# Conditioned linear-attention block on eight cores: tiles 8 to 15 of z turned by DMA in place of PE and ACT

## The chip, the cores and the metric

The kernel runs on all 8 cores of one Trainium2 chip. Each core computes a quarter of the tokens of one of the two sequences, and no core waits for another. The metric is the device time of the slowest core in microseconds (us).

## What is computed

x is 2 x 2048 tokens of 512 columns. The reference, cut to what matters:

```
xn = layer_norm(x, norm_g, norm_b)
q, k, v = xn @ Wq + bq, xn @ Wk + bk, xn @ Wv + bv      # 16 heads of 32
q = softmax(q, over the 32 of a head)
k = softmax(k, over the 2048 tokens)
ctx = einsum('bnhd,bnhl->bhdl', k, v)
y = einsum('bnhd,bhdl->bnhl', q, ctx)
scale, shift = split(silu(cond) @ emb_W + emb_b)
h = layer_norm(y, sn_g, sn_b) * (1 + scale) + shift
out = x + cond * (silu(h) @ out_W + out_b)
```

The softmax of k runs over all tokens of a sequence. So each core computes k for all 2048 tokens of its sequence, and q and the output only for its own 512.

## The kernel before, in words

**Tiles and groups.** The 2048 tokens are 16 tiles of 128, in 8 pairs (g, for loads and statistics) and 4 groups of 4 tiles (h, for the products of k). A core's own tokens are tiles 0 to 3. z is the normalised x. It is kept as two float16 halves, a high one (zh, by DVE, `high_z`) and a low one, the rest of z in float32 minus zh (zl, by POOL, `low_z_first` and `low_z`; z in float32 is ACT's, `normalise_tile`). The weights have high and low halves as well, and each product is the sum of three: high by high, low by high, high by low.

**Turned z.** k of group h, column block j (0 to 3), needs z with its columns on the partitions: zT. For each tile PE turns four blocks of 128 x 128 of zh and four of zl into one PSUM bank (`turn_z`, L942), and ACT copies the bank to SBUF (`keep_zT`, L451). zT has three slots: group 0 has slot 0 (read again for q), group 2 has slot 2, and groups 1 and 3 share slot 1, so tiles 12 to 15 wait until the products of group 1 are done (semaphore k_done at 8).

**Products of k.** PE does 12 products of 128x512 for each (h, j) (`product_k`, L956). ACT brings the result to kT (`keep_k`, L456), and DVE takes its maximum (`column_max`, L606). Before the products of group h, PE turns no more of that group; between them, ahead of each (h, j), it turns tile 4 (h + 1) + j of the next group.

**The order of the rest.** Each engine has its own row of instructions, written out by hand, and waits on semaphores. Between the maxima DVE does the statistics and high halves of the later pairs, the high and low parts of wq (L707, L715) and, behind the maximum of (2, 0), the sum for the bias of q over the rows of Wq (`sum_columns`, L635, L638, L646). PE needs this sum right behind the products of (2, 2) (`spread_bias(0)`, L1027), and a second one, for v, behind (3, 0). The maxima of the last group lead to the exponentials of k. Their halves are turned by 16 DMA transposes (L265) of 128 x 1024 float16 each, into the slots of zT, and then come the long products g (L1001) of z with them.

**SP's row of DMAs.** SP issues all loads, one after another on one queue: x and the weights, from 27.6 us on the last two pairs of x, then the front half of emb_W (L244), the rows of cond and out_b, each spread over all 128 partitions (L245, L246), and, behind the low half of wk and the bias of k, the back half of emb_W (L250), which DVE reads behind the last maximum of group 2. Then it waits for the bias sum to load out_W (L254), and after that come the transposes of the exponentials.

Of the kernel before, what the change touches and what calls it, by code (L numbers as in the profile page):

```python
# [16 lines left out]
F16 = mybir.dt.float16  # L17
# [5 lines left out]
P = 128  # L23
# [12 lines left out]
def linear_attention_block(nc, x, chunk_rows, bias_rows, cond, out_b, Wq, Wk, Wv, emb_W, out_W, out):  # L36
    T, D = x.shape
    OWN = out.shape[0]
    C = D // P
    DH = D // HEADS  # L40
    HC = P // DH
    NP = T // (2 * P)
# [4 lines left out]
    TG = 4  # L47
    GR = NP * 2 // TG
# [3 lines left out]
    FIRST = 2 * TG  # L52
# [4 lines left out]
    def chunked(w):  # L57
        return w.rearrange("(j p) n -> p j n", p=P)
# [4 lines left out]
    with ExitStack() as ctx:  # L63
        def sb(name, shape, dt=F32):
            return ctx.enter_context(nc.sbuf_tensor(name, shape, dt))
# [53 lines left out]
        x_own = sb("x_own", [P, NO, 2, D])  # L119
        x_ring = sb("x_ring", [P, RING, 2, D])  # L120
        z_sb = sb("z_sb", [P, 2, 2, D])
        zh = sb("zh", [P, 2 * NP, D], F16)
        zl = sb("zl", [P, 2 * NP, D], F16)
        zT = sb("zT", [P, 3, 2, C, W], F16)
        kT = sb("kT", [P, C, T])

# [44 lines left out]
        def zT_slot(h):  # L171
            return 0 if h == 0 else 2 - h % 2

        def zT_of(t):
            return zT[:, zT_slot(t // TG), :, :, t % TG * P:(t % TG + 1) * P]
# [39 lines left out]
        S = {n: ctx.enter_context(nc.semaphore(n)) for n in names}  # L215
        wk_in = [ctx.enter_context(nc.semaphore(f"wk_in{j}")) for j in range(C)]
        e_in = [ctx.enter_context(nc.semaphore(f"e_in{n}")) for n in range(NE)]
        x_in = {g: ctx.enter_context(nc.semaphore(f"x_in{g}")) for g in range(1, NP)}

        block = ctx.enter_context(nc.Block())  # L220
# [2 lines left out]
        def _(sp):  # L223
# [24 lines left out]
            sp.wait_ge(S["wk_lo"], C)  # L248
            sp.wait_ge(S["kb_done"], 1)
            sp.dma_start(emb_parts[1], chunked(emb_W)[:, C // 2:C, :]).then_inc(S["emb_back_in"], 16)  # L250

            sp.wait_ge(S["wq_lo"], C)
            sp.wait_ge(S["t_bias_ready"], 1)
# [2 lines left out]
            for n in range(NE):  # L256
                h, j = divmod(n, C)
                sp.wait_ge(S["el_ready"], n + 1)
                if j == 0:
# [3 lines left out]
                    else:  # L263
                        sp.wait_ge(S["g_group"], h - 1)
                sp.dma_start_transpose(out=e16[h][:, :, :, j * P:(j + 1) * P].rearrange("p s t d -> p (s t) d"),  # L265
                                       in_=eT[:, n % ES, :, :].rearrange("p s t -> p (s t)")).then_inc(e_in[n], 16)
# [146 lines left out]
        def _(act):  # L413
# [18 lines left out]
            def make_z(g):  # L432
                act.wait_ge(S["x_stat_ready"], g + 1)

                if g < FIRST // 2 + 2:
                    act.wait_ge(S["zl_first"], 2 * (g - 2) + 2)
                else:
                    act.wait_ge(S["zl_ready"], g - FIRST // 2 - 1)
                for u in range(2):
                    normalise_tile(2 * g + u)  # L440
# [4 lines left out]

            def keep_zT(t):
                act.wait_ge(S["zT_turned"], t + 1)
                if t >= 3 * TG:

                    act.wait_ge(S["k_done"], 2 * C)  # L450
                act.activation(zT_of(t), ps16[:, T_BANK + t % 2, :].rearrange("p (s j t) -> p s j t", s=2, j=C),  # L451
                               ACT.Copy).then_inc(S["zT_ready"], 1)

            def keep_k(h, j):
                act.wait_ge(S["k_done"], C * h + j + 1)
                act.activation(kT[:, j, h * W:(h + 1) * W], ps[:, K_BANK + j, :], ACT.Identity,  # L456
                               scale=inv_k[:, 0:1]).then_inc(S["k_ready"], 1)
# [51 lines left out]
            first_z(7)  # L509
            for h in range(GR):  # L510
                for j in range(C):
                    if h + 1 < GR and (h, j) not in ((0, 0), (0, 1)):
                        keep_zT(TG * (h + 1) + j)
                    keep_k(h, j)
                    if j % 2 == 1 and 2 * h + 4 + j // 2 < NP:
                        make_z(2 * h + 4 + j // 2)
                    if (h, j) == (2, 3):
                        keep_bias(0, qb_row[:, :], 1.0)
                    elif (h, j) == (3, 1):
                        keep_bias(1, vb_row[:, :], Z_SCALE)  # L520
                    if h == GR - 1 and j > 0:
                        exp_k(j - 1)
# [399 lines left out]
        def _(pe):  # L922
# [7 lines left out]
                last.then_inc(done, 1)  # L930

            def turn_z(t):
                if t < FIRST:
                    pe.wait_ge(S["zl_first"], t + 1)
                else:
                    pe.wait_ge(S["zl_ready"], (t - FIRST) // 2 + 1)
                if t >= 2:

                    pe.wait_ge(S["zT_ready"], t - 1)
                for s, z in enumerate((zh, zl)):  # L940
                    for i in range(C):
                        last = pe.transpose(ps16[:, T_BANK + t % 2, (s * C + i) * P:(s * C + i + 1) * P],  # L942
                                            z[:, t, i * P:(i + 1) * P], ident16[:, :])
                last.then_inc(S["zT_turned"], 1)
# [93 lines left out]
            turn_z(1)  # L1038
            first_group_k()
            for h in range(1, GR):  # L1040
                pe.wait_ge(S["zT_ready"], TG * (h + 1))
                for j in range(C):
                    if h + 1 < GR:
                        turn_z(TG * (h + 1) + j)
                    product_k(h, j)
                    if (h, j) == (1, 1):
                        spread_size(1)
                    elif (h, j) == (2, 2):
                        spread_bias(0)
                    elif (h, j) == (3, 0):  # L1050
                        spread_bias(1)
# [176 lines left out]
```

## Time and profile before

| | us |
|---|---|
| median of two runs (162.59 to 162.75) | 162.67 |
| the profiled execution, its own time | 163.02 |
| its span on the slowest core (core 3) | 161.2 |
| spans of the eight cores | 158.7 to 161.2 |
| PE busy, of the span | 137.8 (86%) |
| DVE busy | 117.6 (73%) |
| ACT busy | 77.7 (48%) |
| POOL busy | 64.6 (40%) |

The span runs from the first to the last instruction on core 3. The profiled execution's own time has 1.8 us around it. Times within the trace count from the start of the span. PE is busy for most of it, but not in all stretches; the stretch in which tiles 8 to 15 are turned lies between 38 and 64 us. The granted clock is TensorE's, 1.00 being 2.4 GHz and 0.50 being 1.2 GHz.

### The profile page before, as it was taken

To read this page: it belongs to the slowest core of one execution; us is meant where nothing else is said; L and a number is where in the kernel's file an instruction comes from. 1 tells how busy PE (TensorE), PEld (TensorE's weight loads), DVE (VectorE), ACT (ScalarE), POOL (GpSimd) and SP (SyncE) were. 2 spreads that over 40 slices of the span, in tenths; PEclk is the share of its full clock that TensorE was granted. 3 is DMA by queue.
4 is the path that set the end of the run, shared out by engine and by line. 5 is a ranking of instruction groups with operands and counts; after the bars stand their busy time and mean duration, and the time that the engine had idled before them with its cause. 6 is when DMAs were issued, how large, how long until landed. Compare 5 with 4: busy or idle time off the path is not lost.

```text
span 161.2 us, 2310 instructions; the slowest of 8 cores (158.7 to 161.2 us)
## 1 busy us (share of the span) xinstructions
PE 137.8 (86%) x833; PEld 81.6 (51%) x833; DVE 117.6 (73%) x227; ACT 77.7 (48%) x126; POOL 64.6 (40%) x83
## 2 busy tenths in 40 slices
PE   0024598998999995999999999999999999949993
PEld 0013477896565543444434447445445578934562
DVE  1399996779968999998888998991564352736662
ACT  3303708599686843329887792104914001254400
POOL 4363476968571500593027799970000000150000
PEclk9999999999999999999999999999999999995999
DMA  4899970339992001700667732923560000000033
GB/s 141 223 304 279 376 244 6 132 102 253 111 215 104 2 0 15 249 0 0 130 131 41 158 65 56 157 50 43 99 122 0 0 0 4 0 0 0 0 130 130
DMA packets 21966, 16.41 MB, mean 102 GB/s; under 512 B 17315, under 2 KB 17603, under 8 KB 21956
## 3 DMA queue, kind: packets, MB, share of 16 engines
q1 hardware_dynamic: 21904, 16.26, 41.4%
q8 instruction: 6, 0.10, 0.3%
q14 instruction: 4, 0.03, 0.1%
q10 hardware_dynamic: 52, 0.02, 0.1%
HBM read 11.03 MB, written 1.05 MB: 75 GB/s over the span
## 4 chain that ended last, share of the span: by engine, by line
PE 62%; DVE 17%; ACT 6%; issue 5%; POOL 4%; DMA 4%; SPq 1%; DVEq 0%; ACTq 0%; POOLq 0%
PE ps L1001 26%; PE ps L956 14%; PE ps L1133 4%; DMA raw_a<-in_Wk 4%; PE ps L928 3%; DVE zh L593 3%; DVE wq L715 3%; PE ps L1095 2%; DVE bn L584 2%; PE ps L942 2%; DVE size_c L676 2%; PE ps L1184 2%; ACT kT L456 2%; PE ps L1140 2%; DVE k_max L606 2%
## 5 line engine op out<-in xcount | busy, mean ns | idle before, releaser
L956 PE MATMUL ps<-zT,wk 128*128 128x512 f16 (+1 forms) x240 | 46.2, 350 | 3.8 <-ACT zT L451 3.8
L1001 PE MATMUL ps<-zT,zh 128*128 128x512 f16 x128 | 38.1, 379 | 0.0
L956 PEld LDWEIGHTS ps<-zT,wk 128*128 128x128 f16 x240 | 24.2, 104 | 21.7 <-ACT zT L451 4.0
L1001 PE MATMUL ps<-zT,zl 128*128 128x512 f16 x64 | 24.3, 379 | 0.0
L625 DVE TENSOR_TENSOR raw_c<-z_sb,raw_c 128x512 f16<-128x512 f32 x16 | 16.7, 1059 | 6.6 <-ACT raw_c L478 6.4
L451 ACT ACTIVATE zT<-ps 128x1024 f16<-128x1024 f16 x16 | 16.2, 1020 | 10.4 <-PE ps L942 10.4
L1001 PEld LDWEIGHTS ps<-zT,zh 128*128 128x128 f16 x128 | 12.5, 98 | 13.8
L456 ACT ACTIVATE kT<-ps,inv_k 128x512 f32<-128x512 f32 x16 | 10.9, 690 | 12.4 <-PE ps L956 12.3
L400 POOL TENSOR_SCALAR y_half_v<-y_mv 128x2 f32<-128x2 f32 x2 | 0.5, 235 | 33.4 <-DVE y_mv L872 33.4
L942 PE MATMUL ps<-ident,zh 128*128 128x128 f16 x64 | 6.7, 230 | 8.1 <-POOL zl L300 7.4
L606 DVE TENSOR_REDUCE k_max<-kT 128x1 f32<-128x512 f32 x16 | 10.7, 677 | 3.2 <-ACT kT L456 3.1
L478 ACT ACTIVATE raw_c<-z_sb 128x512 f16<-128x512 f32 x16 | 10.1, 632 | 4.4 <-DMA zT<-raw_c 3.9
L350 POOL TENSOR_SCALAR wv<-wv,cols 128x512 f32<-128x512 f32 x4 | 7.6, 1903 | 10.8 <-DVE t_bias L646 10.8
L593 DVE TENSOR_SCALAR zh<-x_ring,root,nmr 128x512 f16<-128x512 f32 x12 | 9.8, 857 | 2.6 <-POOL nmr L365 2.6
L473 ACT ACTIVATE z_sb<-kT,m_neg 128x512 f32<-128x512 f32 x16 | 11.4, 712 | 0.6 <-DVE m_neg L619 0.6
L300 POOL TENSOR_TENSOR zl<-z_sb,zh 128x512 f16<-128x512 f32 x8 | 9.8, 1240 | 4.4 <-DVE zh L593 3.0
L928 PE MATMUL ps<-wq,zT 128*128 128x512 f16 x48 | 10.7, 379 | 0.0
L307 POOL TENSOR_TENSOR zl<-z_sb,zh 128x1024 f16<-128x1024 f32 x4 | 8.5, 2132 | 4.9 <-ACT z_sb L421 4.9
L942 PEld LDWEIGHTS ps<-ident,zh 128*128 128x128 f16 x64 | 5.0, 103 | 10.5 <-issue 7.3
L319 POOL TENSOR_TENSOR x_ring<-x_ring,q_max 128x512 f32<-128x512 f32 x4 | 5.3, 1332 | 11.9 <-DVE q_max L659 11.9
L1001 PEld LDWEIGHTS ps<-zT,zl 128*128 128x128 f16 x64 | 6.2, 98 | 7.6
L421 ACT ACTIVATE z_sb<-x_ring,nmr,root 128x512 f32<-128x512 f32 x12 | 9.2, 814 | 0.0
(128 smaller groups left out, 227.3 us busy)
## 6 DMA issues: line engine op xcount, KB each, us to landing
x_ring<-in_x SPq DMA_DIRECT2D x6, 512.0 KB, 9.6
raw_a<-in_Wk SPq DMA_DIRECT2D x4, 256.0 KB, 6.7
raw_b<-in_Wq SPq DMA_DIRECT2D x1, 1024.0 KB, 12.7
wv<-in_Wv SPq DMA_DIRECT2D x1, 1024.0 KB, 15.8
raw_c<-in_emb_W SPq DMA_DIRECT2D x1, 1024.0 KB, 7.9
raw_a<-in_emb_W SPq DMA_DIRECT2D x1, 1024.0 KB, 13.8
raw_b<-in_out_W SPq DMA_DIRECT2D x1, 1024.0 KB, 6.4
out_own<-z_sb SPq DMA_DIRECT2D x3, 256.0 KB, 2.1
```

The lines of the kernel that those rows point to most:

```text
L300: pool.tensor_tensor(zl[:, t, :], z_sb[:, t // 2 % 2, t % 2, :], zh[:, t, :], ALU.subtract).then_inc(S["zl_first"], 1)
L451: act.activation(zT_of(t), ps16[:, T_BANK + t % 2, :].rearrange("p (s j t) -> p s j t", s=2, j=C), ACT.Copy).then_inc(S["zT_ready"], 1)
L456: act.activation(kT[:, j, h * W:(h + 1) * W], ps[:, K_BANK + j, :], ACT.Identity, scale=inv_k[:, 0:1]).then_inc(S["k_ready"], 1)
L473: act.activation(ek[:, n % ES, :], kT[:, j, h * W:(h + 1) * W], ACT.Exp, bias=m_neg[:, j:j + 1], accum_out=s_part[:, j, h:h + 1]).then_inc ...
L478: act.activation(eT[:, n % ES, 0, :], ek[:, n % ES, :], ACT.Copy).then_inc(S["eh_ready"], 1)
L593: dve.tensor_scalar(zh[:, t, :], x_of(g)[:, t % 2, :], root[:, t:t + 1], nmr[:, t:t + 1], ALU.mult, ALU.add).then_inc(S["zh_ready"], 1)
L606: dve.tensor_reduce(k_max[:, j, h:h + 1], kT[:, j, h * W:(h + 1) * W], AX.X, ALU.max).then_inc(S["kmax_done"], 1)
L625: dve.tensor_tensor(eT[:, n % ES, 1, :], ek[:, n % ES, :], eT[:, n % ES, 0, :], ALU.subtract).then_inc(S["el_ready"], 1)
L928: last = pe.matmul(ps[:, bank, :], part(j), w[:, s, j, :], start=(n == 0), stop=(n == 3 * C - 1))
L942: last = pe.transpose(ps16[:, T_BANK + t % 2, (s * C + i) * P:(s * C + i + 1) * P], z[:, t, i * P:(i + 1) * P], ident16[:, :])
L956: last = pe.matmul(ps[:, K_BANK + j, first:end], wk[:, s, i, j * P:(j + 1) * P], zT[:, zT_slot(h), sz, i, first:end], start=(begins and i ...
L1001: last = pe.matmul(ps[:, G_BANK + c, :], z[:, t, c * P:(c + 1) * P], e[:, s, t % TG, :], start=(t == 0 and n == 0), stop=(t == 2 * NP - 1 ...
```

## The change

zh and zl become the two halves of one tensor z16, so that high and low half of a tile lie side by side, 1024 values in each partition. Tiles 0 to 7 are turned as before. Tiles 8 to 15 are turned by SP, one DMA transpose of 128 x 1024 each, from z16 straight into the tile's place in zT. SP issues them behind the back half of emb_W and ahead of out_W; each waits for its pair's low half (zl_ready), and those of tiles 12 to 15 also for the products of group 1. Each has its own semaphore (zT_in). PE waits for the four of a group ahead of the group's first product. PE's transposes and ACT's copies of these tiles are gone.

```diff
-        zh = sb("zh", [P, 2 * NP, D], F16)
-        zl = sb("zl", [P, 2 * NP, D], F16)
+        z16 = sb("z16", [P, 2 * NP, 2, D], F16)
+        zh, zl = (z16[:, :, s, :] for s in range(2))
...
+        zT_in = {t: ctx.enter_context(nc.semaphore(f"zT_in{t}")) for t in range(FIRST, 2 * NP)}
...
             sp.dma_start(emb_parts[1], chunked(emb_W)[:, C // 2:C, :]).then_inc(S["emb_back_in"], 16)
+
+            for t in range(FIRST, 2 * NP):
+                sp.wait_ge(S["zl_ready"], (t - FIRST) // 2 + 1)
+                if t >= 3 * TG:
+
+                    sp.wait_ge(S["k_done"], 2 * C)
+                sp.dma_start_transpose(out=zT_of(t).rearrange("p s j t -> p (s j) t"),
+                                       in_=z16[:, t, :, :].rearrange("p s c -> p (s c)")).then_inc(zT_in[t], 16)
...
             def keep_zT(t):
                 act.wait_ge(S["zT_turned"], t + 1)
-                if t >= 3 * TG:
-
-                    act.wait_ge(S["k_done"], 2 * C)
...
-                    if h + 1 < GR and (h, j) not in ((0, 0), (0, 1)):
+                    if h == 0 and j >= 2:
                         keep_zT(TG * (h + 1) + j)
...
             def turn_z(t):
-                if t < FIRST:
-                    pe.wait_ge(S["zl_first"], t + 1)
-                else:
-                    pe.wait_ge(S["zl_ready"], (t - FIRST) // 2 + 1)
+                pe.wait_ge(S["zl_first"], t + 1)
...
             for h in range(1, GR):
-                pe.wait_ge(S["zT_ready"], TG * (h + 1))
-                for j in range(C):
-                    if h + 1 < GR:
-                        turn_z(TG * (h + 1) + j)
+                if h == 1:
+                    pe.wait_ge(S["zT_ready"], FIRST)
+                else:
+                    for t in range(TG * h, TG * h + TG):
+                        pe.wait_ge(zT_in[t], 16)
+                for j in range(C):
                     product_k(h, j)
```

On PE, the row of the kernel before from the start of group 1 to its last column (zT, wk: products of k; ident: transposes; diag: the size of wq; t_bias: the bias sum):

```order
L942 MATMUL ps<-ident,zh 128x128 x4
L942 MATMUL ps<-ident,zl 128x128 x4
L956 MATMUL ps<-zT,wk 128x512 x12
L942 MATMUL ps<-ident,zh 128x128 x4
L942 MATMUL ps<-ident,zl 128x128 x4
L956 MATMUL ps<-zT,wk 128x512 x12
L1016 MATMUL ps<-diag,ones 128x128
L942 MATMUL ps<-ident,zh 128x128 x4
L942 MATMUL ps<-ident,zl 128x128 x4
L956 MATMUL ps<-zT,wk 128x512 x12
L942 MATMUL ps<-ident,zh 128x128 x4
L942 MATMUL ps<-ident,zl 128x128 x4
L956 MATMUL ps<-zT,wk 128x512 x12
```

And in the changed kernel, from the start of group 1 to the second bias sum:

```order
L959 MATMUL ps<-zT,wk 128x512 x24
L1019 MATMUL ps<-diag,ones 128x128
L959 MATMUL ps<-zT,wk 128x512 x60
L1030 MATMUL ps<-t_bias,ones 128x512
L959 MATMUL ps<-zT,wk 128x512 x24
L1030 MATMUL ps<-t_bias,ones 128x512
```

All pairs of transposes between the products of groups 1 and 2 are gone, and the products follow each other directly.

On SP, the kernel before, around the back half of emb_W (in_emb_W) and out_W (in_out_W); gate_row and gob_row are the rows of cond and out_b:

```order
L244 DMA raw_c<-in_emb_W 128x2x1024
L245 DMA gate_row<-in_cond 128x512
L246 DMA gob_row<-in_out_b 128x512
L250 DMA raw_a<-in_emb_W 128x2x1024
L254 DMA raw_b<-in_out_W 128x4x512
L265 DMA_TRANSPOSE zT<-raw_c 128x8x128 x16
```

and the changed kernel:

```order
L245 DMA raw_c<-in_emb_W 128x2x1024
L246 DMA gate_row<-in_cond 128x512
L247 DMA gob_row<-in_out_b 128x512
L251 DMA raw_a<-in_emb_W 128x2x1024
L258 DMA_TRANSPOSE zT<-z 128x8x128 x8
L263 DMA raw_b<-in_out_W 128x4x512
L274 DMA_TRANSPOSE zT<-raw_c 128x8x128 x16
```

Eight transposes now stand between the back half of emb_W and out_W.

## Rows read from the trace of the kernel before

**Rows 1.** The cores: span, mean granted clock.

```profile
core 1: 158.7 us, clock 1.000
...
core 3: 161.2 us, clock 0.989
...
core 5: 160.9 us, clock 0.989
...
core 7: 159.3 us, clock 1.000
```

**Rows 2.** Chain of waits, core 3: start us, us, engine and line.

```profile
38.54 0.62 PE ps L942 x8
...
44.78 0.22 PE ps L1016 x2
...
62.08 1.13 PE ps L1027 x2
63.20 0.45 PE ps L942 x8
63.65 5.18 PE ps L956 x24
...
69.69 7.78 PE ps L956 x36
...
78.22 0.70 DVE k_max L606
```

**Rows 3.** Timeline of core 3: start, us, instruction, count, [idle before, releaser].

```profile
48.80 0.69 DVE L606 TENSOR_REDUCE k_max<-kT 128x1 f32<-128x512 f32 x1 [1.87 <-ACT kT L456]
...
57.88 0.67 DVE L606 TENSOR_REDUCE k_max<-kT 128x1 f32<-128x512 f32 x1
...
62.08 1.13 PE L1027 MATMUL ps<-t_bias,ones 128*128 128x512 f32 x2 [1.89 <-DVE t_bias L646]
```

**Rows 4.** Windows of core 5 (clock is third from last); chain of core 3.

```profile
62.00:64.00 2.00, 2.00 (x13) 0.95 (x12) 1.93 (x4) 0.63 (x1) 0.00 (x0) 0.73 0.43 41
64.00:66.00 2.00, 2.00 (x6) 0.74 (x5) 1.93 (x4) 0.39 (x1) 0.18 (x1) 0.50 0.79 264
...
145.32 3.44 PE ps L1133 x8
...
149.77 1.73 PE ps L1133 x8
```

**Rows 5.** SP's timeline of core 3; DMA issues with KB and us to landing.

```profile
34.39 0.46 SPq L245 DMA_DIRECT2D gate_row<-in_cond  x1
...
37.90 0.38 SPq L250 DMA_DIRECT2D raw_a<-in_emb_W  x1
...
raw_a<-in_emb_W SPq DMA_DIRECT2D x1, 1024.0 KB, 13.8
...
gate_row<-in_cond SPq DMA_DIRECT2D x1, 256.0 KB, 11.4
```

**Rows 6.** Groups of instructions: busy us, mean ns, idle before.

```profile
L451 ACT ACTIVATE zT<-ps 128x1024 f16<-128x1024 f16 x16 | 16.2, 1020 | 10.4 <-PE ps L942 10.4
```

**Rows 7.** Timeline of core 3, POOL: the low half of tiles 10 and 11.

```profile
40.54 2.13 POOL L307 TENSOR_TENSOR zl<-z_sb,zh 128x1024 f16<-128x1024 f32 x1 [0.41 <-ACT z_sb L421]
```

**Rows 8.** The line of the DMA transposes, core 3: issue ns, landing us.

```profile
L265 SPq DMA_TRANSPOSE zT<-raw_c x16: 1217/1221/1887, 76.1 to 116.9; - x16
...
DMA to landing us min/median/max: 3.1/3.2/4.3
```

**Rows 9.** Windows of core 3: last two columns are DMA share and GB/s.

```profile
48.00:48.50 0.50, 0.50 (x10) 0.42 (x8) 0.00 (x0) 0.42 (x1) 0.50 (x1) 1.00 1.09 434
...
49.00:49.50 0.50, 0.50 (x4) 0.27 (x3) 0.50 (x2) 0.50 (x1) 0.14 (x1) 1.00 0.65 238
...
50.50:51.00 0.50, 0.50 (x5) 0.27 (x4) 0.41 (x3) 0.00 (x0) 0.00 (x0) 1.00 0.08 33
...
115.00:120.00 5.00, 5.00 (x24) 2.23 (x23) 3.81 (x5) 2.58 (x5) 0.00 (x0) 1.00 0.84 157
```

## The prediction

> **What bounds the kernel now.** I read five views, in this order.
>
> First the cores [rows 1]: the slowest, core 3, takes 161.2 us at a mean clock of 0.989, and the cores whose clock stayed at 1.000 take 158.7 to 159.3. A clock of 0.989 over 161 us is 1.8 us lost, so the slow cores carry something that the others don't, and it has to be known before any edit is priced.
>
> Second, the chain of waits of core 3 from 38 to 88 us [rows 2]. Up to 48 us it runs through PE: eight transposes and twelve products of k (2.59 us, a third of the 7.78 at 69.69), three times over, for the first three columns of group 1. Then it runs through DVE: a maximum, z of the last pair, the high and low parts of wq, two more maxima, and the first bias sum, for which PE waits until 62.08. After it the chain is PE again, to the last product of k at 69.69 + 7.78 = 77.47, then the maximum at 78.22. Behind that stand the products of q and the long run of g, whose operands this change doesn't touch, so what happens before 78 us moves the end one for one.
>
> Third, the idle times in that stretch [rows 3]. DVE sat idle 1.87 us before the maximum of 48.80, since PE was not done with column 2 of group 1. PE sat idle 1.89 us before the bias sum at 62.08. These two waits say what a faster PE buys: the first shrinks, the second grows.
>
> Fourth, TensorE's clock [rows 4]. On core 5 the clock fell to half (0.50, 1.2 GHz) behind the same wait for the bias sum. On core 3 it held there, and fell at 145 us instead, where eight products took 3.44 us and the next eight 1.73: a fall costs 1.7 us, and the 0.989 of the slow cores is one such fall each. Without its own, core 3 would take 159.5 us.
>
> Fifth, the DMA queue of SP [rows 5]. The row of cond that is spread over 128 partitions is issued at 34.39 and lands at 45.8. The back half of emb_W is issued at 37.90, behind it and its twin for out_b, and lands at 51.7, 13.8 us later, though its 1 MB is four times the other's size. So loads are served in the order in which SP issues them, and this one has waited.
>
> **What the change removes.** Tiles 8 to 15 no longer need 64 PE transposes. By the chain eight of them, one tile, hold PE for 0.45 us (63.20) [rows 2], so PE gets back 8 x 0.45 = 3.6 us. ACT no longer copies eight tiles, 8 x 1.02 = 8.2 us of its time [rows 6]; ACT isn't on the chain but for single steps, so I cost this at nothing. What it buys on the path: group 1 begins at 38.54 as before (it still waits for tile 7), and its four columns plus the one size product now end at 38.54 + 4 x 2.59 + 0.22 = 49.1 instead of 51.3. Column 2 is in kT some 1.4 us earlier, so the DVE chain behind it moves up 1.4 us, and the bias sum would be ready at 60.6. One tile between that sum and the end of the products of k is another 0.45 us. If nothing else came, the gain would be 1.9 us.
>
> **What the change adds.** PE now waits at the head of group 2 for the transfers of tiles 8 to 11, all four. SP issues them behind the back half of emb_W, at 38.4 at the earliest: their low halves come from POOL, those of 10 and 11 at 40.54 + 2.13 = 42.7, those of 8 and 9 one pair earlier [rows 7]. Each takes SP 1.22 us to issue [rows 8], so all four are in the queue by 45.2. But by the order of landing they can't start before emb_W has gone through. On core 3 the DMA engines are full until about 49.4; behind that a share of 0.08 is left, still so at 50.5 to 51.0, which is one engine of 16 that is behind [rows 9], and the load lands at 51.7. A transfer needs all of its engines to have landed.
>
> How long are four of them? The trace has 16 transfers of the same shape (128 x 1024 f16 turned in eight blocks): 3.2 us from issue to landing alone, in an empty queue [rows 8]. In a full queue what counts is the occupation: the three issued from 115 us on fill 0.84 of 5 us, 4.2 us, so 1.4 us each [rows 9]. Four take 5.6 us. From 49.4 that gives 55.0, from the engine that is behind 51.2 + 5.6 = 56.8. I take 56.5 for the landing of tile 11, nearer the late engine, since the semaphore waits for it. The bounds: 52.0, if queued transfers went as fast as plain ones do at 48.0 to 48.5 (0.26 MB at 434 GB/s is 0.6 us, four from 49.4), and 57.5, with some tenths from the last byte to the semaphore.
>
> Here a rule bears on the sum. The trace moves 157 GB/s at a share of 0.84, some 190 GB/s at full share, against 434 GB/s for plain loads [rows 9]. The Trainium skill ("Advanced Engine Details and Errata", X-Bar Transpose (TRN2)) says that transposing DMAs on this chip are as fast as regular ones, 350 to 400 GB/s expected. By that an estimate for the four would be 2.8 us and the landing 52.2, and the change would cost nearly nothing. The rows of this kernel speak against it, at least for transfers issued one by one, so the sum goes by 1.4 us each and the faster case is a rival.
>
> PE is free for group 2 at 49.1 and goes on at 56.5: a wait of 7.4 us where there was none. In this profile a wait of 1.9 us was enough to bring the clock down on core 5, and not on core 3. With 7.4 us I expect it to be down on every core when PE goes on. A fall cost 1.7 us each time it is seen [rows 4]; bounds 0 (it recovers at once) and 3.4 (twice as long, since here the clock is already down when PE begins again). I take 2.0, near the value seen.
>
> From the landing on, PE has three columns of group 2 (3 x 2.59 = 7.8), the bias sum (1.13), two columns (5.18), the second sum (0.86) and three columns (7.78) [rows 2], without a transpose: 22.8 us, and 2.0 for the clock. 56.5 + 24.8 = 81.3 against 77.47, so **3.8 us later**. Does DVE hold it up further? The first column of group 2 is in kT at 56.5 + 2.6 + 1.7 + 0.7 = 61.5, where DVE had its maximum at 57.88; the bias sum ends 4.15 us behind the start of that maximum, so at 65.7, and PE comes to it at 56.5 + 7.8 + 2.0 = 66.3. It isn't late. The whole row of DVE work from that maximum to the last one (78.22) takes 20.3 us, so 81.8, beside 81.3 + 0.7 = 82.0 from PE. Both come out together; a slower DVE would cost a tenth or two. Cover gone: PE's old wait at 62.08 is filled now, so there is no slack left to absorb a later landing.
>
> Tiles 12 to 15 wait for group 1's products (49.1), so they are issued at 49.2, 50.4 and, behind the last low half, about 53.7 and 54.9. They land by 56.5 + 4 x 1.4 = 62.1; group 3 starts 12 us after group 2, near 69: hidden. Behind them in SP's row is the load of out_W, which waits for the bias sum, so it moves from 62.1 to 65.7; POOL uses it only behind the maxima of q, past 82 us: hidden. Putting high and low half side by side in one tensor changes strides only, the runs stay 512 long: I cost it at nothing, with a few hundredths of a us to either side for DVE and POOL.
>
> **The sum.** Core 3 without its fall at 145 us: 159.5. Plus 3.8: 163.3. The other cores stand at 158.7 to 159.3 without a fall, and none is taken to be later than core 3. The profiled execution took 163.02 us at a span of 161.2, 1.8 around it, so 165.1; and it lay 0.35 above the median 162.67. Forecast **164.8 us**, 1.3% more.
>
> **Rivals.**
> *A, the queue is quick.* Queued transfers of this kind overlap and take 0.6 to 0.9 us each, so tile 11 lands near 53 us. Then 53 + 24.8 = 77.8, +0.3, and the time is 161.3. For it: the e transfers were never issued closer than 1.2 us, so the trace shows no truly full queue of them. Against it: their engines were at a share above 0.8 all the while. This is also what the skill's sentence above would make of it. Chance 0.15.
>
> *B, no wait at all.* The transfers don't stand behind emb_W but pass it, and land near 47. Then the gain is the 1.9 us of above. But PE would be done with column 2 of group 2 at 49.1 + 7.8 = 56.9 and wait 3.7 us for the sum at 60.6, and the clock would fall there, so 159.5 - 1.9 + 1.7 = 159.3, time 160.8; only where the clock holds it is 159.1. For it: nothing but that the trace has no transfer of this kind behind a load. Against it: the landings in order of issue [rows 5]. Chance 0.08, 0.03 of it below 159.4.
>
> *C, two falls of the clock on one core.* The new wait takes its fall on every core, and the waits at 142 to 145 us stay as they are, so the fall that core 3 shows there [rows 4] comes on top. Price 1.7 us; it decides if it hits a core where tile 11 lands as late as on core 3. Before, it hit core 3 and not core 5. Time 164.8 + 1.7 = 166.5, over 2% slower. A fall of 3.4 us at the new wait comes to the same. Chance 0.20.
>
> *D, the change doesn't unload PE.* Group 2 could be held not by the transfers but by slots or by SP. The slot of group 2 is free from the start, and SP has nothing else to issue between 38.3 us and the bias sum [rows 5]; chance 0.03, time as in the forecast or later.
>
> **How the numbers follow.** The forecast has 0.54. A change of 2% (3.25 us) is about what a measurement of this kernel can tell from no change: below 159.4 or above 165.9. Faster: 0.03, the lucky part of B. Slower: the 0.20 of C, and 0.08 of the forecast's own case and D, where tile 11 lands behind 57.5. Same: 0.69. The range takes in most of A and most of C: 161.2 leaves out B, 167.0 the case with a late landing and a second fall.
>
> **What the changed profile would show.** PE idle before the first product of group 2 for 6 to 8 us, released by the DMA of zT; tile 11 landing at 55 to 57.5; the eight transfers at about 1.4 us of all engines; PEclk at 0.5 in the stretch behind the wait; no idle before the bias sum; last product of k near 81; columns of group 1 with no transposes between them, the last ending at 49.1. The forecast is wrong if the transfers land before 53.5, if the clock stays up behind the wait, or if DVE falls behind so far that the maximum of 78.22 comes later than 82.5.

## The result and the profile after

| | us |
|---|---|
| before, median of the runs beside the changed kernel | 163.05 |
| changed kernel, median of all twelve runs | 167.08 |
| the same, seven undisturbed runs | 166.57 |
| ratio of undisturbed runs, 95% interval | 1.0218 (1.0187 to 1.0248) |
| profiled execution, its own time | 166.38 |
| its span on the slowest core (core 6) | 164.6 |

The change makes the kernel 2.2% slower; with an interval from 1.9 to 2.5% it can't be said on which side of 2% it lies. The forecast was 164.8, its range ended at 167.0, and slower by over 2% had 0.28. In every run of e1, e3, e4 and e11, in two of four of e10, in five of the twelve behind the 167.08 and in one of the ten behind the 163.05, the cores of one die or both stood at a granted clock of 0.81 from some 62 to 70 us on and the run took 180 to 187 us: of such runs only cores and stretches that stayed clear of it are read below, and why it comes is not settled here.

The cores of the changed kernel: span and mean granted clock.

```profile
core 0: 160.1 us, clock 0.979
...
core 2: 164.5 us, clock 0.969
...
core 5: 161.0 us, clock 0.979
core 6: 164.6 us, clock 0.969
```

Before, a core stood at 1.000 or 0.989 [rows 1]. Now none is above 0.979, and the four slowest are at 0.969. This is no chance of one execution: in all eight undisturbed runs on record the slowest core has a mean clock of 0.969.

The chain of waits of core 6, the slowest: start us, us, what.

```profile
37.95 5.35 PE ps L959 x24
...
43.52 5.19 PE ps L959 x24
...
50.91 1.65 POOL z L316
52.56 3.32 DMA zT<-z
...
56.12 4.62 PE ps L959 x12
...
61.49 0.69 DVE k_max L612
...
81.69 0.61 DVE k_max L612
```

Group 1 now runs without transposes between its columns and ends at 43.52 + 5.19 = 48.7. Then the chain leaves PE: it is the landing of a z transpose (52.56 + 3.32 = 55.9), for which PE stands. (The piece of POOL ahead of it is the low half of tiles 14 and 15. The one that tile 11 needs ran from 39.95 to 42.1, so POOL did not hold tile 11 up; it waited for its turn on SP.) The twelve products that follow take 4.62 us, where such a column took 2.59 (24 in 5.18) [rows 2]. From the first maximum of group 2 at 61.49 the row of DVE leads to the last one at 81.69, which stood at 78.22 [rows 2].

TensorE's timeline of core 6, start, us, instruction, count and, in brackets, the idle time before it and what ended it: the head of group 2, the bias sum that PE waited 1.89 us for before [rows 3], and then the products of the output behind the two turns.

```profile
56.12 9.79 PE L959 MATMUL ps<-zT,wk 128*128 128x512 f16 x36 [7.42 <-DMA zT<-z]
65.74 1.08 PE L1030 MATMUL ps<-t_bias,ones 128*128 128x512 f32 x2
...
148.70 3.54 PE L1138 MATMUL ps<-wo,raw_a 128*128 128x512 f16 x8 [1.14 <-DVE raw_a L890]
...
152.95 1.89 PE L1138 MATMUL ps<-wo,raw_a 128*128 128x512 f16 x8
```

Windows of core 6 (the third number from the end is the granted clock, then DMA share and GB/s).

```profile
51.00:52.00 1.00, 0.00 (x0) 0.00 (x0) 1.00 (x2) 0.00 (x0) 1.00 (x1) 1.00 1.08 236
52.00:53.00 1.00, 0.00 (x0) 0.00 (x0) 1.00 (x1) 0.00 (x0) 1.00 (x1) 1.00 1.19 255
...
54.00:56.00 2.00, 0.00 (x0) 0.00 (x0) 2.00 (x5) 0.00 (x0) 0.00 (x0) 0.50 1.03 197
56.00:58.00 2.00, 1.88 (x5) 0.74 (x6) 0.66 (x1) 0.00 (x0) 0.00 (x0) 0.50 0.97 183
58.00:60.00 2.00, 2.00 (x6) 0.69 (x5) 0.00 (x0) 0.00 (x0) 0.00 (x0) 0.52 1.01 197
...
150.00:152.00 2.00, 2.00 (x6) 0.77 (x5) 1.25 (x4) 0.21 (x1) 0.00 (x0) 0.50 0.04 8
```

Two places are at half clock, 1.2 GHz: from about 53 to 60 us, in and behind the new wait, and from about 149 to 152 us, where eight products take 3.54 us (the second eight 1.89). Before, a core showed one such place at most, the tail on core 3 or the bias sum on core 5 [rows 4]. Now all eight cores have the first, and six of the eight (0 to 4 and 6) have the second as well.

SP's row on core 6, and the issue of single transposes (count, duration ns min/median/max, first and last start); the last of these views also has the landing.

```profile
37.33 0.38 SPq L251 DMA_DIRECT2D raw_a<-in_emb_W  x1
37.80 21.58 SPq L258 DMA_TRANSPOSE zT<-z  x8
```

```profile
L258 SPq DMA_TRANSPOSE zT<-z x1: 8236/8236/8236, 37.8 to 37.8; - x1
...
L258 SPq DMA_TRANSPOSE zT<-z x2: 5071/6654/8236, 37.8 to 46.1; - x2
...
L258 SPq DMA_TRANSPOSE zT<-z x3: 1282/1310/1328, 51.2 to 54.0; - x3
...
DMA to landing us min/median/max: 3.3/3.3/3.3
```

The loads ahead of them: KB and us from issue to landing.

```profile
raw_a<-in_emb_W SPq DMA_DIRECT2D x1, 1024.0 KB, 14.0
...
gate_row<-in_cond SPq DMA_DIRECT2D x1, 256.0 KB, 10.7
```

The transpose of tile 8 holds SP for 8.2 us and that of tile 9 for 5.1; only behind those does one take 1.3 us, and it then lands 3.3 us later. The back half of emb_W lands at 37.33 + 14.0 = 51.3. So the transfers weren't all in the queue while it went through: tile 8 was through SP at 46.0 only, tile 9 at 51.2, and tile 11 was issued at 52.6. The four landed at 52.3, 53.2, 54.5 and 55.9. Over the cores the wait ahead of group 2 was 7.42, 7.18, 7.07 and 6.43 us on cores 6, 2, 4 and 1, and 2.8 to 4.7 on the other four. The length goes with emb_W, which landed 13.1 to 14.0 us after its issue on those four, and 9.6 to 11.4 on the others: one core of each neighbouring pair is late.

### The profile page after: what moved, and what is told of

The parts are those of the page before. It is cut to its first block, busy times and chain, and to the rows that moved or that the text cites. A ratio compares the mean times of both kernels' runs of the same rounds, so it can differ in the third digit from the quotient of the medians.

```text
span 164.6 us, 2178 instructions; the slowest of 8 cores (160.1 to 164.6 us)
## 1 busy us (share of the span) xinstructions
PE 136.0 (83%) x769; PEld 78.4 (48%) x769; DVE 119.3 (72%) x227; ACT 70.0 (43%) x118; POOL 64.6 (39%) x83
## 4 chain that ended last, share of the span: by engine, by line
PE 55%; DVE 17%; ACT 7%; DMA 7%; issue 6%; POOL 5%; SPq 2%; POOLq 0%; DVEq 0%; ACTq 0%
PE ps L1004 25%; PE ps L959 10%; DMA x_own<-in_x 5%; PE ps L1138 4%; PE ps L934 3%; DVE t_bias L641 3%; DVE t_emb L641 3%; DVE k_max L612 2%; PE ps L1100 2%; ACT z_sb L430 2%; DVE bn L590 2%; DMA zT<-z 2%; PE ps L1189 2%; PE ps L1145 2%; PE ps L1129 1%
## 5 line engine op out<-in xcount | busy, mean ns | idle before, releaser
L1004 PE MATMUL ps<-zT,z 128*128 128x512 f16 x192 | 42.6, 379 | 0.0
L1004 PEld LDWEIGHTS ps<-zT,z 128*128 128x128 f16 x192 | 18.8, 98 | 21.3
L612 DVE TENSOR_REDUCE k_max<-kT 128x1 f32<-128x512 f32 x16 | 10.7, 677 | 6.0 <-ACT kT L462 5.9
L599 DVE TENSOR_SCALAR z<-x_ring,root,nmr 128x512 f16<-128x512 f32 x12 | 11.2, 977 | 1.9 <-POOL nmr L374 1.9
L479 ACT ACTIVATE z_sb<-kT,m_neg 128x512 f32<-128x512 f32 x16 | 11.4, 710 | 1.1 <-DVE m_neg L625 1.1
L457 ACT ACTIVATE zT<-ps 128x1024 f16<-128x1024 f16 x8 | 8.0, 1019 | 7.3 <-PE ps L945 7.3
L934 PE MATMUL ps<-wq,zT 128*128 128x512 f16 x48 | 10.7, 379 | 0.3 <-DVE x_ring L660 0.3
L309 POOL TENSOR_TENSOR z<-z_sb,z 128x512 f16<-128x512 f32 x8 | 9.7, 1224 | 3.1 <-DVE z L599 1.7
L945 PE MATMUL ps<-ident,z 128*128 128x128 f16 x64 | 5.6, 242 | 6.1 <-POOL z L309 6.1
L316 POOL TENSOR_TENSOR z<-z_sb,z 128x1024 f16<-128x1024 f32 x4 | 8.6, 2156 | 3.1 <-ACT z_sb L430 3.1
L1138 PE MATMUL ps<-wo,raw_a 128*128 128x512 f16 x24 | 7.3, 460 | 1.1 <-DVE raw_a L890 1.1
L945 PEld LDWEIGHTS ps<-ident,z 128*128 128x128 f16 x64 | 4.7, 110 | 6.6 <-issue 5.8
L492 ACT ACTIVATE x_ring<-ps 128x512 f32<-128x512 f32 x4 | 2.3, 596 | 12.8 <-PE ps L1014 12.8
```

Of the source, the lines that this page charges most:

```text
L479: act.activation(ek[:, n % ES, :], kT[:, j, h * W:(h + 1) * W], ACT.Exp, bias=m_neg[:, j:j + 1], accum_out=s_part[:, j, h:h + 1]).then_inc ...
L599: dve.tensor_scalar(zh[:, t, :], x_of(g)[:, t % 2, :], root[:, t:t + 1], nmr[:, t:t + 1], ALU.mult, ALU.add).then_inc(S["zh_ready"], 1)
L612: dve.tensor_reduce(k_max[:, j, h:h + 1], kT[:, j, h * W:(h + 1) * W], AX.X, ALU.max).then_inc(S["kmax_done"], 1)
L934: last = pe.matmul(ps[:, bank, :], part(j), w[:, s, j, :], start=(n == 0), stop=(n == 3 * C - 1))
L1004: last = pe.matmul(ps[:, G_BANK + c, :], z[:, t, c * P:(c + 1) * P], e[:, s, t % TG, :], start=(t == 0 and n == 0), stop=(t == 2 * NP - 1 ...
L1138: pe.matmul(ps[:, y_bank(t), :], silu_of(0, t, j), wo[:, s, j, :], start=(j == 0 and s == 0), stop=False)
```

## The experiments

Theory: a long wait ahead of group 2, because emb_W and the two rows stand ahead of the transposes in SP's row, costs its own time; the rest of the loss is the clock, which falls behind this wait and again in the tail. Rivals: the layout of z16, the transposes themselves, or a wait with another cause. "Filler products" below are products of 128x512 into a bank that holds nothing at that time, some 0.23 us each, whose result nobody reads:

```
def keep_busy(n, bank):
    for i in range(n):
        pe.matmul(ps[:, bank, :], ident16[:, :], wk[:, 0, i % C, :], start=True, stop=True)
```

### Where the wait comes from

**e8_layout**, the kernel before with the two halves in one tensor, all turned by PE:

```diff
-        zh = sb("zh", [P, 2 * NP, D], F16)
-        zl = sb("zl", [P, 2 * NP, D], F16)
+        z16 = sb("z16", [P, 2 * NP, 2, D], F16)
+        zh, zl = (z16[:, :, s, :] for s in range(2))
```

> The kernel before with zh and zl as the two halves of the one tensor z16, and nothing else of the change. Theory (the layout costs nothing): the time of the kernel before, within 0.3%. Rival (writes and reads with twice the stride, or the order in which halves meet in memory, cost DVE, POOL or PE something): 0.5% or more to either side, and longer z instructions in the profile.

Measured: 163.13 us, ratio 1.0002 (0.9985 to 1.0019). The layout costs nothing that can be measured.

**e1_order**, the changed kernel with tiles 8 to 11 issued right behind the loads of x, then emb_W, tiles 12 to 15, and the rows of cond and out_b last:

```diff
+            for t in range(FIRST, 3 * TG):
...
             sp.dma_start(emb_parts[0], chunked(emb_W)[:, 0:C // 2, :]).then_inc(S["emb_front_in"], 16)
-            sp.dma_start(gate_row[:, :], as_row(cond).broadcast_to([P, D])).then_inc(S["gate_in"], 16)
-            sp.dma_start(gob_row[:, :], as_row(out_b).broadcast_to([P, D])).then_inc(S["outb_in"], 16)
...
-            for t in range(FIRST, 2 * NP):
+            for t in range(3 * TG, 2 * NP):
...
+            sp.dma_start(gate_row[:, :], as_row(cond).broadcast_to([P, D])).then_inc(S["gate_in"], 16)
+            sp.dma_start(gob_row[:, :], as_row(out_b).broadcast_to([P, D])).then_inc(S["outb_in"], 16)
```

The body of both loops is that of the changed kernel.

> The changed kernel, with SP's row in another order: the transposes of tiles 8 to 11 come right behind the last x load, then emb_W (both halves), then the transposes of tiles 12 to 15, and the rows of cond and out_b last. Theory (the wait for tile 11 comes from what stands ahead of it in the queue): tile 11 is issued at about 44 and lands at about 47.2, group 2 starts at 49 without a wait on every core, and the last product of k ends near 75.6 where no clock fall comes. PE then waits 3 to 4 us for the bias sum, with a clock fall there on most cores. Time 160.5 to 162.5, 4 to 6 us under the changed kernel, within 2% of the kernel before. Rival (the transfers themselves are slow or contend, whatever stands ahead): tile 11 lands behind 53 still, and the time stays at 165 or more.

The time of this kernel is not measured. On the two clear cores (2 and 3, spans 160.2 and 159.4) the timelines and windows show the mechanism; here core 3, SP's and PE's timeline and two windows.

```profile
37.98 6.88 SPq L250 DMA_TRANSPOSE zT<-z  x4
...
46.78 9.88 PE L968 MATMUL ps<-zT,wk 128*128 128x512 f16 x45
60.96 2.07 PE L1039 MATMUL ps<-t_bias,ones 128*128 128x512 f32 x2 [4.31 <-DVE t_bias L661]
...
60.00:62.00 2.00, 1.04 (x2) 0.52 (x3) 1.93 (x5) 0.00 (x0) 0.00 (x0) 0.62 0.42 121
62.00:64.00 2.00, 2.00 (x6) 0.58 (x5) 1.93 (x3) 0.00 (x0) 0.00 (x0) 0.53 0.80 96
```

The four transposes are through SP at 44.9, the wait ahead of group 2 is gone, and PE runs on without a break to the bias sum, for which it now waits 4.3 us (the sum is ready at 61.0). There the clock falls, to 0.62 and 0.53 in the windows. On all eight cores this wait is 4.3 to 4.5 us, and all eight fall. So the order was the cause of the wait, and what PE no longer does is handed to another wait, the one that the prediction's case B named (it said 3.7 us).

**e4_half**: tiles 8 to 11 stay with PE, and only 12 to 15 are turned by DMA.

```diff
-            for t in range(FIRST, 2 * NP):
+            for t in range(3 * TG, 2 * NP):
...
                 for j in range(C):
+                    if h == 1:
+                        turn_z(TG * (h + 1) + j)
                     product_k(h, j)
```

> Half of the change: tiles 8 to 11 are turned by PE and copied by ACT as in the kernel before, tiles 12 to 15 by DMA transposes as in the changed one. Theory (all of the loss is the wait at group 2): no wait at group 2, the last product of k ends 0.4 us earlier than before, the time is that of the kernel before, 162.5 to 163.2. Rival (the transfers for group 3, the tensor z16 or the load of out_W that is issued later cost something too): over 164.

The time is not measured here either. No wait at a group's head; the wait for the bias sum is 3.22 us on every core. Of the two clear cores, core 6 held its clock over it and has a span of 159.2, core 7 fell and has 162.0. So the late transfers of tiles 12 to 15 are hidden, as forecast, and the loss of the changed kernel sits in tiles 8 to 11.

**e10_rows_last**: the changed kernel with only the rows of cond and out_b moved behind the z transposes; emb_W stays ahead of them.

```diff
-            sp.dma_start(gate_row[:, :], as_row(cond).broadcast_to([P, D])).then_inc(S["gate_in"], 16)
-            sp.dma_start(gob_row[:, :], as_row(out_b).broadcast_to([P, D])).then_inc(S["outb_in"], 16)
...
             for t in range(FIRST, 2 * NP):
...
+            sp.dma_start(gate_row[:, :], as_row(cond).broadcast_to([P, D])).then_inc(S["gate_in"], 16)
+            sp.dma_start(gob_row[:, :], as_row(out_b).broadcast_to([P, D])).then_inc(S["outb_in"], 16)
```

> The changed kernel with the two broadcast rows (cond and out_b) issued behind the z transposes instead of ahead of them; emb_W stays ahead. My theory (the queue is full because these rows move slowly, so that emb_W's landing and the issue of the transposes are held up): emb_W lands at about 46 us, tile 11 at 49.5 to 50.5, the wait ahead of group 2 is at most 1.5 us; the wait for the bias sum is then 3 to 4 us with a fall of the clock on most cores, and undisturbed cores have spans of 159.4 to 160.5. Rival (emb_W's 2 MB alone fill the queue): tile 11 lands after 53 us and group 2 waits 4 us or more.

SP's timeline and issue line on core 3, its wait for the bias sum, and the two waits of PE on core 1:

```profile
37.68 17.93 SPq L256 DMA_TRANSPOSE zT<-z  x8
...
L256 SPq DMA_TRANSPOSE zT<-z x8: 1217/1270/4921, 37.7 to 54.4; - x8
...
60.66 2.08 PE L1031 MATMUL ps<-t_bias,ones 128*128 128x512 f32 x2 [3.32 <-DVE t_bias L653]
...
50.60 7.93 PE L960 MATMUL ps<-zT,wk 128*128 128x512 f16 x36 [2.20 <-DMA zT<-z]
```

The eight transposes hold SP for 17.9 us in place of 21.6, the longest 4.9 us in place of 8.2, and the back half of emb_W lands 7.5 to 8.7 us after its issue, near 45 to 46 us. Group 2 starts between 48.6 and 50.9, and PE waits 2.2 us at most. So it is the two slow rows, 0.25 MB each spread over 128 partitions, that kept the queue full, not emb_W's 2 MB. My bound of 1.5 us for the wait was too low: on cores 1 and 7 it was 2.20 and 2.12, on 2 and 5 it was 1.76 and 1.73. The kernel took 162.29 and 161.89 us, two runs only, beside 162.88 of the kernel before. The clock fell on cores 0, 3, 4 and 6, which waited 3.1 to 3.7 us for the bias sum, and held on 1, 2, 5 and 7, which waited 1.95 to 2.4: half of the cores, not most.

### What the clock costs

**e2_warm_wait**: the changed kernel with 28 fillers ahead of the wait of group 2.

```diff
                 else:
+                    if h == 2:
+                        keep_busy(28, T_BANK)
                     for t in range(TG * h, TG * h + TG):
                         pe.wait_ge(zT_in[t], 16)
```

> The changed kernel, with 28 products of 128x512 more on PE ahead of the wait for tile 11, 6.0 us of work into a bank that is free there and read by nobody. Everything else is the same, so the landing stays at 56 on the slow cores. Theory (the clock's fall behind the wait is a cost of its own, about 2.0 us on the slow cores): the 12 products of column 0 of group 2 take 2.6 us and not 4.6, and the slow cores end 1.5 to 2 us earlier, 165.0 to 165.5. Rival (the clock costs nothing, since DVE holds the path behind the wait anyway): the first column is faster, but the last product of k comes no earlier and the time stays within 0.5 us of the changed kernel.

Measured: 163.99 us, ratio 1.0058 (1.0026 to 1.0091), which is 1.6% or 2.6 us less than the changed kernel's 1.0218, with the wait still there. PE's timeline of core 0, a window of it (granted clock third from the end), and the first output products of core 4:

```profile
48.55 6.21 PE L951 MATMUL ps<-wk,ident 128*128 128x512 f16 x28
56.37 7.93 PE L963 MATMUL ps<-zT,wk 128*128 128x512 f16 x36 [1.61 <-DMA zT<-z]
...
56.00:58.00 2.00, 1.64 (x8) 0.81 (x9) 0.67 (x2) 0.00 (x0) 0.00 (x0) 1.00 1.02 191
...
144.57 3.44 PE L1144 MATMUL ps<-wo,raw_a 128*128 128x512 f16 x8 [1.13 <-DVE raw_a L890]
```

PE still can't start group 2 before 56.37, but it does so at full clock, 2.4 GHz, and the products of k end at 78.85 on this core, 1.6 us before the 80.47 of the changed kernel's core 6. It saved more than expected; the tail fell on only two of the eight cores (2 and 4; 3.44 us on core 4) in place of six. Whether a fall at 53 us makes one at 149 us more frequent, or this is chance, the profiles don't settle.

**e3_warm_tail** and **e11_after_tail**: fillers in the tail alone, ahead of the first turn and behind it, 14 and 4 in e3 (shown), 5 and 4 in e11.

```diff
+            keep_busy(14, CTX_BANKS[0])
             turn_pair(0)
+            keep_busy(4, CTX_BANKS[0])
             pe.wait_ge(S["wo_lo"], 1)
```

> The changed kernel, with 14 products of 128x512 more on PE ahead of the turning of y's first pair and 4 more behind it (3.0 and 0.9 us of work in stretches where PE stands idle), into a free bank. Theory (the fall of the clock at 144 to 152 us, on six of eight cores of the changed profile, sets the slowest core): no core shows a clock under 1.00 between 140 and 155 us, the eight products L1138 take 1.7 to 1.9 us on all cores and not 3.5, and the time falls by 1.5 us, to about 165.4. Rival (filling the wait doesn't hold the clock, or delays the turning as much as it gives): the time stays at 166.5 to 167.5.

e3's clock did as expected (no fall between 140 and 155 us on the four clear cores), its time didn't: 14 fillers take 3.2 us where PE was idle for 1.2. From the start of the same product of y the turn came 7.13 us later on core 4 (140.07 to 147.20), in place of 5.47 in the changed kernel (140.72 to 146.19), and this ate the gain; the clear cores have spans of 163.8 to 165.2. e11 repeats it with the right number:

> The changed kernel with 5 and 4 filler products in the tail alone (the amounts that stand on the path of nothing, in place of the 14 and 4 of e3), and the wait of group 2 left as it is. Theory: the two falls are separate and add up, so the fall at 52 to 60 us stays on every core (mean clock 0.979), the eight products behind the turn take 1.93 us on every core, the slowest span is 162.5 to 163.3, and undisturbed runs take 164.5 to 165.5 us, 1.0 to 1.4% over the kernel before. With e2 (164.0, only the first fall held off) and e9 (162.8, both) this makes a square. Rival: tail falls come of the K phase's own fall, so that fillers in the tail change nothing and the time stays near 167.

Head of group 2 and tail on core 4, then the spans of two of the clear cores:

```profile
56.20 6.05 PE L963 MATMUL ps<-zT,wk 128*128 128x512 f16 x16 [6.83 <-DMA zT<-z]
...
149.37 1.93 PE L1142 MATMUL ps<-wo,raw_a 128*128 128x512 f16 x8 [0.27 <-DVE raw_a L890]
...
core 4: 163.6 us, clock 0.979
core 5: 160.8 us, clock 0.989
```

The first fall is still there (16 products in 6.05 us), the second is gone: eight products take 1.93 us on all six clear cores. The late cores 4 and 6 end at 163.6 and 163.1, 1 to 1.5 us under the 164.6 of the changed kernel, the upper one 0.3 above what I expected. The mean clock is 0.979 only on the late ones; those that waited 4.0 to 5.3 us have 0.989, so their fall was shorter, which I had wrong. The time of the whole kernel is not measured.

**e9_after_warm**: both, 28 fillers ahead of the wait and 5 and 4 in the tail.

> The changed kernel with its wait and its order kept, and filler products at both places where its clock falls: 28 ahead of the wait of group 2 (as in e2) and 5 and 4 in the tail (as in e6). My theory (the wait for tile 11 costs its own time, the rest is two falls of the clock): no granted clock below 0.99 on any core, the products of k's group 2 still begin at 56 to 56.5 us on the late cores, the slowest span 161.4 to 161.9, the time 163.2 to 163.5 us, about the kernel before. Rival (the wait or the transposes cost something else beside it): 164 us or more with the clock at full speed.

```profile
48.77 6.21 PE L951 MATMUL ps<-wk,ident 128*128 128x512 f16 x28
55.35 7.93 PE L963 MATMUL ps<-zT,wk 128*128 128x512 f16 x36 [0.37 <-DMA zT<-z]
...
core 1: 160.3 us, clock 1.000
```

Measured: 162.79 us, ratio 1.0007 (0.9982 to 1.0031), no core under 0.997. Lower than the 163.2 to 163.5 that I expected: in this profile tile 11 came some 0.8 us earlier than in that of the changed kernel. With its long wait left in, and its clock held, the changed kernel is level with the kernel before, whose own falls are left in.

### What is left without falls

**e7_before_warm**: the kernel before with 8 fillers ahead of the bias sum and 5 and 4 in the tail. In e7 the fillers follow a wait for the high half of wq, so that they stand close to the sum:

```diff
                     elif (h, j) == (2, 2):
+                        pe.wait_ge(S["wq_hi"], C)
+                        keep_busy(8, SMALL_BANK)
                         spread_bias(0)
```

**e5_order_warm**: e1 with 17 fillers ahead of the bias sum. **e6_order_warm_tail**: e5 with 5 and 4 in the tail as well.

```diff
                     elif (h, j) == (2, 2):
+                        keep_busy(17, T_BANK)
                         spread_bias(0)
```

> The kernel before, unchanged but for 8 products of 128x512 more on PE ahead of its wait for the bias sum (1.8 us of the 1.9) and 5 and 4 more in the tail as in e6_order_warm_tail. Theory (each slow core of the kernel before carries one fall of the clock, 1.7 us): all cores at 1.00, spans of 158.7 to 159.4, time 161.0 to 161.4, 1% under the kernel before. Rival (the slowest core is slow for another reason than the clock): 162.5 to 163.1 still.

> The kernel of e1_order with 17 products of 128x512 more on PE (3.8 us, into a free bank) where it waits 4.3 us for the bias sum. Theory (with the transfers out of the way, all that is left of the loss is the clock's fall behind the bias wait, and the runs of e1_order with a clock of 0.81 come from cores that fall and rise together): the clock holds at 60 to 65 us, the last product of k ends near 75.5 on core 3's time, undisturbed cores take 157.5 to 158.2, or 1.7 more with a fall at 145 us; time 160 to 161.5, and few runs or none with cores at 0.81. Rival (the runs at 0.81 come from the new order itself or from the chip): times of 178 to 182 again, in most runs.

> The kernel of e5_order_warm with 5 products of 128x512 more ahead of the turning of y's first pair and 4 behind it, 1.1 and 0.9 us in idle stretches of PE of 1.2 and 1.1 us that the profiles show there. Theory (no wait, no fall anywhere): all cores at 1.00 up to the end, spans of 157.5 to 158.3, time 159.3 to 160.3, which is 2% under the kernel before and 4% under the changed one. Rival (the few products don't hold the clock in the tail, or stand in its way): 161 or more.

| kernel | wait at group 2, us | falls of the clock in its profile | us | ratio to before (95%) |
|---|---|---|---|---|
| before | none | one on some cores | 163.05 | 1 |
| e7, before with fillers | none | none | 161.50 | 0.9911 (0.9887 to 0.9936) |
| changed | up to 7.4 | one on all, two on six | 166.57 | 1.0218 (1.0187 to 1.0248) |
| e2 | filled, rest up to 1.6 | tail, two cores | 163.99 | 1.0058 (1.0026 to 1.0091) |
| e9 | filled, rest up to 0.5 | none | 162.79 | 1.0007 (0.9982 to 1.0031) |
| e5, new order with fillers | none | tail, one core; 0.81 from 152 us on two | 161.81 | 0.9935 (0.9903 to 0.9967) |
| e6, and tail | none | none | 160.57 | 0.9857 (0.9829 to 0.9884) |

e6 on core 2: fillers, the bias sum, and the span.

```profile
56.95 3.83 PE L960 MATMUL ps<-wk,ident 128*128 128x512 f16 x17
61.43 1.12 PE L1043 MATMUL ps<-t_bias,ones 128*128 128x512 f32 x2 [0.65 <-DVE t_bias L661]
...
core 2: 158.7 us, clock 1.000
```

e6 is the best version, 1.4% under the kernel before. Three of the times lie above what I had expected, e5 and e6 by 0.3 us and e7 by 0.1. At equal clock (e7 against e6) turning eight tiles by DMA, in the new order, gives 0.9911 - 0.9857 = 0.5%, 0.9 us. Case B had 1.9 us for it, with the bias sum ready at 60.6; here it is ready at 61.4, and PE waits for it [0.65 <-DVE t_bias].

## Why the prediction was wrong

In shares of the kernel before, the loss adds up like this: the wait itself, less the time that PE gets back, is e9 against e7, 1.0007 - 0.9911 = 1.0%, 1.6 us; the falls of the changed kernel are 1.0218 - 1.0007 = 2.1%, 3.4 us; off goes what falls cost the kernel before, 0.9%, 1.5 us. Together 2.2%, 3.5 us. Each of the ratios has an interval of some 0.3% to either side.

- *The landing of tile 11.* Forecast 56.5, on the slowest core 55.9 (PE goes on at 56.12). The time was right, the way to it only in part, so some of it is luck. "Each takes SP 1.22 us to issue, so all four are in the queue by 45.2" didn't happen: SP stood 8.2 and 5.1 us with the first two, and only these were in the queue when emb_W had landed at 51.3. They landed 1.0 and 0.9 us behind each other (52.3, 53.2; 236 and 255 GB/s in the windows of 51 to 53 us), quicker than the 1.4 us of the sum and near case A. Tiles 10 and 11 came 1.3 and 1.4 us apart, because SP issued them so; each landed 3.3 us after its issue, about as long as one alone takes [rows 8]. The 1.4 us read from rows 9 was such a pace too: there the transfers were issued at 114.1, 115.5 and 116.9. So the slow issue made up for the quicker transfers, and case A's price of a transfer came nearer than the forecast's, though its landing at 53 did not come. The Trainium skill ("Advanced Engine Details and Errata", X-Bar Transpose (TRN2)) has transposing DMAs as fast as regular ones, 350 to 400 GB/s; these windows stay under that, at 183 to 197 GB/s from 54 to 60 us, where they came at SP's pace, and at 236 and 255 from 51 to 53 us, with two in the queue.
- *The cause of the wait.* That transfers land in order of issue behind emb_W [rows 5] was right as far as it went. What makes that load late are the two rows ahead of it (e10: without them it lands after 7.5 to 8.7 us, not 14.0). Moving the transposes ahead takes the wait away (e1), moving the two rows behind leaves 2.2 us of it at most (e10).
- *The wait.* Forecast 7.4 us on the slowest core, measured 7.42. The other four cores had 2.8 to 4.7.
- *The first fall.* Forecast 2.0 us and on every core. On core 6 twelve products took 4.62 against 2.59: 2.0 us, and the fall is there on all eight (36 products in 9.46 to 10.76 us in place of 7.93, so 1.5 to 2.8 us). The Trainium skill ("TensorE: Matmul & The Clock Gate", Loop structure matters more than you think) warns of a loop in which TensorE waits about 8 us for a DMA and then works at the lower clock; behind 7.42 us of idle the trace shows 0.50. e2 shows that it was the idle time: the same wait, filled, leaves the clock at 1.00.
- *The stretch up to the end of k.* First maximum of group 2 forecast at 61.5, measured 61.49; the last at 81.8 to 82.0, measured 81.69. PE's last product of k was forecast at 81.3 and came at 80.47, with no effect, since DVE's row set the end, as the forecast had it that both come out together. No wait for the bias sum is left, and tiles 12 to 15 are hidden.
- *The step that failed: "Core 3 without its fall at 145 us: 159.5. Plus 3.8: 163.3."* This takes the fall in the tail off and puts the new one in its place, and case C, both on one core, stood at 0.20. Core 6 without its tail fall (3.54 against 1.93, 1.6 us) would have 163.0, and e11's late cores have 163.1 and 163.6: the 163.3 was right for a core with one fall. But both is the normal case. The two waits at 142 to 145 us don't change (1.21 and 1.14 us on core 6, as before), so there was no reason for their falls to go. Case C's price was right too: 166.5, and the profiled execution took 166.38. The metric is the slowest of eight cores, and four are late here. In the profile of the changed kernel all four late cores fell in the tail, and in each of the eight undisturbed runs the slowest core has the mean clock of 0.969 that in this profile only these four have. The chance had been taken as that of one core. The traces of the kernel before and of e8, its twin in time, show a tail fall on 3 of 16 cores; for one of four late cores that makes 1 - (13/16)^4 = 0.56, an estimate that takes them as independent. They may not be: no core of before, e8 or e10 that fell at the bias sum (3, 5 and 4 cores) fell in the tail too. Why six of eight did after the fall at 53 us stays open. "Before, it hit core 3 and not core 5" should have been read the other way round: before, the slowest core had a clock of 0.989 or less in every run whose cores are on record, and the new wait would set a floor under all of them.
- *A smaller term.* The median was set 0.35 under the profiled execution, as before the change; this time it lies 0.2 above it (166.57 to 166.38). Case C's 166.5 has this term in it and came out all the same.

## What to carry to other kernels

When a DMA is added in front of TensorE, look at what already stands in that queue, above all small transfers that spread a row over all partitions, and put the new one ahead of what isn't due yet. Price a wait twice, by its length and by the clock behind it, and count the falls of a program on eight cores by the chance that any late core has both, not one core. Where a wait can't be removed, a few products into a free bank, no longer than the idle time, held the clock at their place in every kernel tried here (e2, e5, e6, e7, e9, e11).

## What the hardware showed that I had not expected

- A DMA transpose that is issued while earlier loads fill the queue blocks SP: 8.2 and 5.1 us for the first two on core 6, 1.3 us for the rest. The second came free at 51.2, as emb_W landed at 51.3. The plain load ahead of them took 0.38 us to issue into the same queue. Whatever stands behind them on SP waits too.
- A row of 2 KB spread over 128 partitions (0.25 MB written) took 10.7 us from issue to landing in the changed kernel and with its twin held up 1 MB behind it by 5 to 6 us (14.0 against 7.5 to 8.7); issued later, into an emptier queue, the row of cond landed in 3.4 to 7.1 us (e1, e10).
- Idle time of TensorE and the clock, over all of these profiles in the stretch of k: idle times of 0.2 to 1.8 us brought no fall (the longest are 1.61 in e2 and 1.76 in e10); 1.9 us did on some cores [rows 3, 4]; 1.95 to 2.4 us on none of four (e10); 3.1 to 3.7 us on all four of e10, and 3.22 us on six of the eight cores of e4, not on 2 and 6; in the changed kernel 2.8 to 7.4 us on all eight, and in e1 4.3 to 4.5 us on all eight. So between 1.9 and 3.7 us these traces show both outcomes, and one of them doesn't tell what the next will do. In the tail two waits of 1.2 and 1.1 us, close together, were enough on one core before [rows 4] and on six in the changed kernel.
